# Attention with one ring of three PSUM bank pairs for maxima and scores, and value products two key tiles at a time

## The chip, the cores and the metric

The kernel runs on one core of one Trainium2 chip. The metric is the device time of one launch in microseconds (us); the kernel before takes 1826.92 us (median of 3 runs, 1826.49 to 1831.88). A change of up to 0.3% is counted as no change.

## The reference

What is computed, for 16 samples of `x[16, 256, 512]`:

```python
Q, K, V = (einsum('oc,bct->bto', W, x) in 16 heads of 16)       # per sample, 512 positions
att = softmax(mask(Q K^T / 4 + b))                                # 512 x 512 for each of 16 heads
y   = att V                                                       # [512, 256] per sample, transposed back
gate, up = split(y' @ ternary(w_gate_up).T)                       # 2 x 2048 wide
h   = rms_norm(silu(gate) * up)
out = x + h @ ternary(w_proj).T
```

The ternary weights have one scale per group of 64 elements. All products are at float32 precision: q and k are split into a leading and a remaining part, so that one product with three 16-row parts (and rows for bias, shift and maximum) gives a score.

## The kernel before

`attention()` handles the 16 samples ("batches") one after the other, then `feed_forward()` does the rest. The five engines run instruction streams written out by hand; semaphores tie them together. A batch has 32 units: 4 steps (a step is a group of 4 heads, `NG` = 4) of 8 units (`UNITS` = 8). Three stages of three different groups share each unit `j` of step `st`:

- **Maxima** of the group `s` of this step. TensorE makes two score tiles of 128 queries x 512 keys, one for an odd and one for an even head (`max_bank`, L730 to L737), each in its own bank of `mx_ps`. VectorE takes the maximum of each bank (`tensor_reduce`, L554). The two matmuls stand at the start and at the end of a unit, and each waits until the maximum before the last is done (`max_done`), since there are two banks.
- **Scores and exponentials** of the group `s - 2`: two matmuls (L705) fill a bank pair of `sc_ps[j % 2]`, keys on partitions; ScalarE takes the exponential of the pair, 128 x 1024, in one instruction (L459). The matmuls wait for the exponential two units back.
- **Value products** of the group `s - 2` or `s - 3` (`values`, L739 to L749): per key tile `k`, four matmuls of 32 columns side by side, recorded as eight. They stand at the end of units 0, 2, 4 and 6 of a step, one key tile each.

The odd and the even head of a pair sit on partitions 64 and up, and 0 and up. The matmul weights of one are on other rows of the array than those of the other.

Some units carry a further turn of TensorE, put behind the value products: a transpose of the finished maxima (units 0, 8, 16, 24 of the batch; L645), q and k projections of the next batch (units 3, 6, 10, 13; six matmuls, L630), its v projections (21, 27; twelve, L639), and transposes of the results (20, 23, 25, 26; L649). They all use the one bank `misc`, so each waits for the copy of the one before. VectorE also copies k (L542), finishes the results (L563, L565) and handles the scales of the ternary weights (L570 to L583); ScalarE copies q, v and maxima, splits and casts. GpSimd splits, SyncE issues all transfers. On each engine the order is that of the program text.

PSUM has eight banks: four in `sc_ps`, two in `mx_ps`, and `av_ps` and `misc`.

Of the kernel before, what the change touches and what calls it, by code (L numbers as in the profile page):

```python
# [30 lines left out]
CT, TT = C // P, T // P  # L31
UNITS = 2 * TT
AV_LAG = 4
# [18 lines left out]

CHUNKS = 3
WG = T // QUANT


def wait(eng, sem, value, passed=None):

    if isinstance(value, int) and value <= 0:
        return
    eng.wait_ge(sem, value)  # L63
    if passed is not None and not isinstance(value, int):
        eng.sem_inc(passed, 1)


def attention(nc, x, mask, wq, wk, wv, b, w_gate_up, w_proj, parts_d, bias_d, y_d, wgu_d, wp_d, gu_n, qk_even, gu_in):
    with ExitStack() as ctx:
# [39 lines left out]
        wq1 = sb("wq1", [P, CHUNKS, T], BF16)  # L109
        wq2 = sb("wq2", [P, CHUNKS, T], BF16)  # L110

        sc_ps = [ctx.enter_context(nc.psum_tensor(f"sc_ps{i}", [P, 2, T], F32)) for i in range(2)]
        mx_ps = [ctx.enter_context(nc.psum_tensor(f"mx_ps{i}", [P, T], F32)) for i in range(2)]
        av_ps = ctx.enter_context(nc.psum_tensor("av_ps", [P, T], F32))
        misc = ctx.enter_context(nc.psum_tensor("misc", [P, T], F32))

# [293 lines left out]
        def _(act):  # L410
# [39 lines left out]
                wait(act, max_split, group)  # L450
                act.activation(max_f[:, :], misc[0:GH * TT, 0:P], ACT.Copy, scale=1.0 / SHIFT).then_inc(max_copied, 1)

            def exps(group, j):
                unit = UNITS * group + j
                k, half = j // 2, j % 2
                wait(act, scored, unit + 1)
                if half == 0:
                    wait(act, av_done, TT * (group - 1) + k + 1)
                act.activation(probs[:, k, 2 * half:2 * half + 2, :], sc_ps[j % 2][:, :, :], ACT.Exp).then_inc(exp_done, 1)  # L459

            def copy_av(group, g):
                wait(act, av_done, TT * group + TT)
# [10 lines left out]
            def step(batch, par, st, turns, exp_group, av_group):  # L473
                for j in range(UNITS):
                    unit = UNITS * st + j
                    kind, i = turns.get(unit - 1, (None, None))
                    if j == AV_LAG - 1 and av_group is not None:
                        copy_av(av_group, (st + 1) % NG)
                    if kind == "max":
                        copy_max(4 * batch + i)  # L480
                    if exp_group is not None:
                        exps(exp_group, j)
                    if kind == "qk":
                        if i < 2:
                            copy_q(batch + 1, i)
                        lead(batch + 1, i)
                    if kind == "v":
                        copy_v(batch + 1, 1 - par, i)
                    if unit == 0 and 3 in turns:
                        lead_x(batch + 1)  # L490
                    if turns and unit in CAST_AT:
                        n = CAST_AT.index(unit)
                        cast_w(batch, n // 3, n % 3)
# [15 lines left out]
        def _(dve):  # L509
# [35 lines left out]
            copy_k(0, 0, 0, 2)  # L545
            copy_k(0, 0, 0, 3)

            def max_bank(s, par, i):
                n = GH * TT * s + i
                c = GP * TT * (i % 2) + i // 2  # L550
                wait(dve, max_scored, n + 1)
                if i == 0:
                    wait(dve, max_turned, s - 1)
                dve.tensor_reduce(out=neg_max[:, par, c:c + 1], in_=mx_ps[i % 2][:, :], axis=AX.X, op=ALU.max,  # L554
                                  negate=True).then_inc(max_done, 1)

            def y_tile(batch, i, bank=misc):
                n = TT * batch + i
# [28 lines left out]
            def body(batch, half, par, first, last):  # L587
                turns = turns_of(first, last)
                for unit in range(NG * UNITS):
                    st, j = unit // UNITS, unit % UNITS  # L590
                    s = 4 * batch + st
                    max_bank(s, st % 2, 2 * j)
                    kind, i = turns.get(unit - 1, (None, None))
                    if kind == "qk" and i >= 2:
                        copy_k(batch + 1, half + par, 1 - par, i)
                    if unit - 1 in SUM_AT:
                        scale_w(batch, SUM_AT.index(unit - 1))
                    max_bank(s, st % 2, 2 * j + 1)
                    if unit - 1 in SUM_AT:
                        limit_w(batch, SUM_AT.index(unit - 1))  # L600
                    if unit in COMPARE_AT:
                        compare_w(batch, COMPARE_AT.index(unit))
                    if unit in SUM_AT:
                        sum_w(batch, SUM_AT.index(unit))
                    if turns.get(unit, (None,))[0] == "y":
                        y_tile(batch - 1, turns[unit][1])

            bodies(dve, body)
            for i in range(TT):
                y_tile(NB - 1, i, (misc, *mx_ps, misc)[i])  # L610

        @block.tensor
        def _(pe):
# [27 lines left out]
                last.then_inc(v_ready, 1)  # L641

            def turn_max(group, par):
                wait(pe, max_done, GH * TT * group + GH * TT)
                pe.transpose(misc[0:GH * TT, 0:P], neg_max[:, par, :], ident[:, :]).then_inc(max_turned, 1)  # L645

            def turn_y(i, bank=misc):
# [27 lines left out]
            def step(batch, half, par, st, turns, previous, exp, av, with_max, first=False):  # L675

                s = 4 * batch + st
                if with_max:
                    if first and st == 0:
                        pe.wait_ge(shift_in, 128)  # L680
                    wait(pe, qkx_in[par][st], 16 * LOADS * (half + 1))

                def probs_times_v():

                    a = j - AV_LAG
                    lag = 3 if a < 0 else 2
                    if a % 2 == 0 and (av if a < 0 else exp):
                        values(s - lag, (st - lag) % NG, par if st >= lag else 1 - par, a % UNITS // 2,
                               batch if st >= lag else batch - 1)

                for j in range(UNITS):
                    k, hh = j // 2, j % 2
                    if with_max:
                        max_bank(s, par, st, 2 * j)
                    if exp:
                        group, g = s - 2, (st + 2) % NG
                        gpar = par if st >= 2 else 1 - par
                        unit = UNITS * group + j
                        if j == 0:
                            wait(pe, max_in, 64 * group + 64)  # L700
                        wait(pe, exp_done, unit - 1)
                        pair = GP * g + hh
                        for odd in (1, 0):
                            rows = slice(HALF * odd, HALF * odd + ROWS)
                            last = pe.matmul(sc_ps[j % 2][:, odd, :], qk[gpar][rows, 1, pair, P * k:P * k + P],  # L705
                                             qk[gpar][rows, 0, pair, :], start=True, stop=True)
                        last.then_inc(scored, 1)
                    if with_max:
                        max_bank(s, par, st, 2 * j + 1)
                    probs_times_v()  # L710
                    if UNITS * st + j not in turns:
                        continue
                    kind, i = turns[UNITS * st + j]
                    after(*previous)
                    if kind == "max":
                        turn_max(4 * batch + i, (st - 1) % 2)
                        previous = ("max", batch, i)
                    elif kind == "qk":
# [12 lines left out]
            def max_bank(s, par, st, i):  # L731

                odd, pair, q = i % 2, GP * st + i // (2 * TT), i // 2 % TT
                rows = slice(HALF * odd, HALF * odd + ROW_MAX)
                wait(pe, max_done, GH * TT * s + i - 1)
                pe.matmul(mx_ps[i % 2][:, :], qk[par][rows, 0, pair, P * q:P * q + P],  # L736
                          qk[par][rows, 1, pair, :], start=True, stop=True).then_inc(max_scored, 1)  # L737

            def values(group, g, par, k, batch):  # L739

# [26 lines left out]
            for i in range(TT):  # L767
                if i == TT - 1:
                    after("y", NB - 1, 0)
                turn_y(i, (misc, *mx_ps, misc)[i])  # L770


def feed_forward(nc, x, y_d, wp_d, out, gu_n, gu_in):
# [374 lines left out]
```

## Time and profile before

| | |
|---|---|
| median of 3 runs | 1826.92 us |
| profiled execution | 1825.99 us, its span 1824.2 us |
| attention | up to about 1081 us of the span |
| feed-forward | from about 1088 us |
| TensorE, matmuls | 1666.2 us busy (91%) |
| VectorE | 1007.9 us (55%), of it L554: 662.1 us in 1024 instructions |
| ScalarE | 995.9 us (55%), of it L459: 521.6 us in 512 instructions |
| granted TensorE clock, mean | 0.979 of full |

The busy time of TensorE is that of modelled, pipelined matmuls, and holds their latency too. A row of the timeline gives the start of a group of like instructions in a row, the time from the first start to the last end, engine, line, operation, output and inputs, their number, and in brackets how long the engine stood idle before it and who ended that. VectorE instructions that follow each other overlap by some 0.04 us in the record.

### The profile page before, as it was taken

Reading aid. Unit: us, or ns where it says so; the run is one execution under the profiler, and the core shown is the slowest. Engines: PE = TensorE matmul, PEld = TensorE weight load, DVE = VectorE, ACT = ScalarE, POOL = GpSimd, SP = SyncE. Lnnn points to the kernel's source line nnn. Section 1 sums busy time; section 2 is a strip of 40 time slices with the busy share of each in tenths; the row PEclk is TensorE's granted clock in tenths of the full one; section 3 lists DMA queues with packets and bytes.
Section 4 is the critical chain, followed back from the end, with each engine's and each line's share of the span. In section 5 each row is a group of like instructions: output and inputs, shape, how many; then the busy total and the mean of one; then the engine's idle time right before and its main releaser. Section 6 shows DMA issues by size and latency. Waiting matters only on the chain. (4 is left out here: it accounts for less than half of the span.)

```text
span 1824.2 us, 28917 instructions
## 1 busy us (share of the span) xinstructions
PE 1666.2 (91%) x8524; PEld 1011.7 (55%) x8524; DVE 1007.9 (55%) x1709; ACT 995.9 (55%) x1453; POOL 605.1 (33%) x594
## 2 busy tenths in 40 slices
PE   4799899989989998999899879999999999999997
PEld 3334334334333343433343237888888888888886
DVE  1568777777877877787778834232323232323232
ACT  2267776777777767667767765333333343433332
POOL 2144334334333433343244212333333332324221
PEclk9789999999999999999999999999999999999999
DMA  4443444344344434543443322001111010101010
GB/s 140 111 130 94 136 134 132 100 135 139 110 123 128 145 91 129 148 118 113 125 127 103 121 89 79 24 16 55 32 38 46 23 46 23 46 23 46 0 47 23
DMA packets 108223, 159.08 MB, mean 87 GB/s; under 512 B 14576, under 2 KB 46064, under 8 KB 108176
## 3 DMA queue, kind: packets, MB, share of 16 engines
q1 hardware_dynamic: 108176, 158.49, 29.0%
q8 instruction: 25, 0.41, 0.1%
q14 instruction: 22, 0.18, 0.0%
HBM read 100.43 MB, written 56.69 MB: 86 GB/s over the span
## 5 line engine op out<-in xcount | busy, mean ns | idle before, releaser
L554 DVE TENSOR_REDUCE neg_max<-mx_ps 128x1 f32<-128x512 f32 x1024 | 662.1, 685 | 231.1 <-PE mx_ps L736 229.5
L459 ACT ACTIVATE probs<-sc_ps 128x1024 f32<-128x1024 f32 x512 | 521.6, 1021 | 249.9 <-PE sc_ps L705 248.0
L942 POOL TENSOR_TENSOR ssq<-ssq,sq 128x512 f32<-128x512 f32 x120 | 167.8, 1398 | 451.8 <-ACT sq L990 451.8
L1018 DVE TENSOR_TENSOR h<-up_ps,silu 128x512 f32<-128x512 f32 x128 | 88.5, 692 | 412.7 <-PE up_ps L1087 341.8
L736 PE MATMUL mx_ps<-qk_even 50*128 50x512 f32 x512 | 226.7, 496 | 64.7 <-DVE neg_max L554 49.7
L746 PE MATMUL av_ps<-probs,vx 128*32 128x512 f32 x2048 | 275.4, 610 | 0.2
L736 PE MATMUL mx_ps<-qk_odd 50*128 50x512 f32 x512 | 221.2, 475 | 49.0 <-DVE neg_max L554 48.7
L988 ACT ACTIVATE hh<-h 128x512 fp32r<-128x512 f32 x128 | 80.9, 632 | 255.1 <-DVE h L1018 255.1
L736 PEld LDWEIGHTS mx_ps<-qk_even 50*128 50x128 f32 x512 | 89.3, 193 | 212.7 <-DVE neg_max L554 173.5
L358 POOL TENSOR_TENSOR parts<-qk_f,parts 128x512 fp32r<-128x512 f32 x64 | 81.9, 1279 | 362.9 <-ACT parts L432 362.9
L1087 PE MATMUL gate_ps<-yh,wgu 128*128 128x512 f32 x512 | 199.3, 389 | 1.4 <-POOL power L931 1.4
L1075 PE MATMUL out_ps<-wp,hh 128*128 128x512 f32 x512 | 200.1, 391 | 0.4 <-DVE hl L1022 0.4
L1075 PE MATMUL out_ps<-wp,hl 128*128 128x512 f32 x512 | 199.3, 389 | 0.0
L1087 PE MATMUL gate_ps<-yl,wgu 128*128 128x512 f32 x512 | 199.2, 389 | 0.0
L1087 PE MATMUL up_ps<-yh,wgu 128*128 128x512 f32 x512 | 199.2, 389 | 0.0
L1087 PE MATMUL up_ps<-yl,wgu 128*128 128x512 f32 x512 | 199.2, 389 | 0.0
L736 PEld LDWEIGHTS mx_ps<-qk_odd 50*128 50x128 f32 x512 | 86.9, 187 | 195.4 <-DVE neg_max L554 176.1
L705 PE MATMUL sc_ps<-qk_even 52*128 52x512 f32 x512 | 183.0, 459 | 0.0
L982 ACT ACTIVATE silu<-gate_ps 128x512 f32<-128x512 f32 x128 | 76.7, 599 | 193.9 <-PE gate_ps L1087 193.9
L705 PE MATMUL sc_ps<-qk_odd 52*128 52x512 f32 x512 | 172.7, 447 | 1.1 <-ACT probs L459 1.0
L1022 DVE TENSOR_TENSOR hl<-h,hh 128x512 fp32r<-128x512 f32 x128 | 88.6, 692 | 87.9 <-ACT hh L988 87.9
L1087 PEld LDWEIGHTS gate_ps<-yh,wgu 128*128 128x128 f32 x512 | 96.1, 188 | 21.5 <-POOL power L931 1.5
(95 smaller groups left out, 2194.1 us busy)
## 6 DMA issues: line engine op xcount, KB each, us to landing
parts_d<-parts SPq DMA_DIRECT2D x128, 256.0 KB
qk_even<-parts_d SPq DMA_DIRECT2D x128, 128.0 KB
qk_odd<-parts_d SPq DMA_DIRECT2D x128, 128.0 KB
xs<-in_x_dram SPq DMA_DIRECT2D x16, 512.0 KB, 3.4
qk_even<-parts_d SPq DMA_DIRECT2D x128, 64.0 KB
wf<-in_L_ffn_w_gate_up_dram SPq DMA_DIRECT2D x32, 256.0 KB, 2.8
qk_odd<-parts_d SPq DMA_DIRECT2D x128, 64.0 KB
y_d<-y_s SPq DMA_DIRECT2D x16, 512.0 KB, 3.0
```

Of the source, the lines that this page charges most:

```text
L358: pool.tensor_tensor(parts[:, slot, 1, :], qk_f[:, slot, :], parts[:, slot, 0, :], ALU.subtract).then_inc(qk_split, 1)
L459: act.activation(probs[:, k, 2 * half:2 * half + 2, :], sc_ps[j % 2][:, :, :], ACT.Exp).then_inc(exp_done, 1)
L554: dve.tensor_reduce(out=neg_max[:, par, c:c + 1], in_=mx_ps[i % 2][:, :], axis=AX.X, op=ALU.max, negate=True).then_inc(max_done, 1)
L705: last = pe.matmul(sc_ps[j % 2][:, odd, :], qk[gpar][rows, 1, pair, P * k:P * k + P], qk[gpar][rows, 0, pair, :], start=True, stop=True)
L736: pe.matmul(mx_ps[i % 2][:, :], qk[par][rows, 0, pair, P * q:P * q + P], qk[par][rows, 1, pair, :], start=True, stop=True).then_inc(max_sc ...
L746: last = pe.matmul(av_ps[32 * h:32 * h + 32, :], vx[:, par, k, GH * g + h, :], probs[:, k, h, :], start=(k == 0), stop=(k == TT - 1), tile ...
L942: pool.tensor_tensor(ssq[:, par, :], ssq[:, par, :], sq[:, f % 2, :], ALU.add).then_inc(ssq_done, 1)
L988: act.activation(hh[:, f % 2, :], h[:, f % 2, :], ACT.Copy).then_inc(hh_done, 1)
L1018: dve.tensor_tensor(h[:, f % 2, :], up_ps[f % 2][:, :], silu[:, f % 2, :], ALU.mult).then_inc(h_done, 1)
L1022: dve.tensor_tensor(hl[:, f % 2, :], h[:, f % 2, :], hh[:, f % 2, :], ALU.subtract).then_inc(hl_done, 1)
L1075: last = pe.matmul(out_ps[i][:, :], part[:, f % 2, P * i:P * i + P], wp[:, f, :], start=(f == 0 and part is hh), stop=(f == FT - 1 and par ...
L1087: last = pe.matmul(bank[f % 2][:, :], wgu[:, k, col + P * f:col + P * f + P], part[:, par, k, :], start=(k == 0 and part is yh), stop=(k = ...
```

## The change

`sc_ps` and `mx_ps` become one ring of three bank pairs. Every use in the order of the program (maxima of unit 0, scores of unit 0, maxima of unit 1, ...) takes the next pair. A batch has 64 uses, two batches 128, which three does not divide; so one place is left out in every second batch (`RING_SKIP`). The two maximum matmuls of a unit now stand together ahead of the scores and fill one pair, and VectorE takes both maxima in one instruction over 128 x 1024. `slot_free` waits for whoever used the pair last: maxima of a unit wait for the exponential of two units back, scores wait for the maxima of the unit before. Value products are made for two key tiles at a time, at units 2 and 6 of a step. `limit_w` moves one unit later on VectorE.

```diff
+RING = 3
+RING_SKIP = 2 * NG * UNITS + 2 * 28
+def ring_slot(par, unit, side):
+    place = 2 * NG * UNITS * par + 2 * unit + side
+    return (place + (place >= RING_SKIP)) % RING
...
-        sc_ps = [ctx.enter_context(nc.psum_tensor(f"sc_ps{i}", [P, 2, T], F32)) for i in range(2)]
-        mx_ps = [ctx.enter_context(nc.psum_tensor(f"mx_ps{i}", [P, T], F32)) for i in range(2)]
+        ring = [ctx.enter_context(nc.psum_tensor(f"ring{i}", [P, 2, T], F32)) for i in range(RING)]
...
-                act.activation(probs[:, k, 2 * half:2 * half + 2, :], sc_ps[j % 2][:, :, :], ACT.Exp).then_inc(exp_done, 1)
+                act.activation(probs[:, k, 2 * half:2 * half + 2, :], ring[slot][:, :, :], ACT.Exp).then_inc(exp_done, 1)
...
-                dve.tensor_reduce(out=neg_max[:, par, c:c + 1], in_=mx_ps[i % 2][:, :], axis=AX.X, op=ALU.max,
-                                  negate=True).then_inc(max_done, 1)
+                dve.tensor_reduce(out=neg_max[:, st_par, :].rearrange("p (o c) -> p c o", o=2)[:, j, :],
+                                  in_=ring[slot][:, :, :], axis=AX.X, op=ALU.max, negate=True).then_inc(max_done, 1)
...
-                    max_bank(s, st % 2, 2 * j)
+                    max_pair(s, st % 2, j, ring_slot(par, unit, 0))
                     kind, i = turns.get(unit - 1, (None, None))
                     if kind == "qk" and i >= 2:
                         copy_k(batch + 1, half + par, 1 - par, i)
                     if unit - 1 in SUM_AT:
                         scale_w(batch, SUM_AT.index(unit - 1))
-                    max_bank(s, st % 2, 2 * j + 1)
-                    if unit - 1 in SUM_AT:
-                        limit_w(batch, SUM_AT.index(unit - 1))
+                    if unit - 2 in SUM_AT:
+                        limit_w(batch, SUM_AT.index(unit - 2))
...
-                    a = j - AV_LAG
-                    lag = 3 if a < 0 else 2
-                    if a % 2 == 0 and (av if a < 0 else exp):
-                        values(s - lag, (st - lag) % NG, par if st >= lag else 1 - par, a % UNITS // 2,
-                               batch if st >= lag else batch - 1)
+                    if j not in (2, 6):
+                        return
+                    lag = 3 if j == 2 else 2
+                    if av if j == 2 else exp:
+                        for k in ((2, 3) if j == 2 else (0, 1)):
+                            values(s - lag, (st - lag) % NG, par if st >= lag else 1 - par, k,
+                                   batch if st >= lag else batch - 1)
...
-                        max_bank(s, par, st, 2 * j)
+                        slot_free(batch, par, UNITS * st + j, 0)
+                        max_pair(par, st, j)
...
-                        wait(pe, exp_done, unit - 1)
+                        slot_free(batch, par, UNITS * st + j, 1)
...
-                    if with_max:
-                        max_bank(s, par, st, 2 * j + 1)
...
+            def slot_free(batch, par, unit, side):
+                user = last_user(batch, par, unit, side)
+                if user is not None:
+                    passed = NG * UNITS * batch + unit - user[1] + 1
+                    if user[0] == 0:
+                        wait(pe, max_done, passed)
+                    else:
+                        wait(pe, exp_done, passed - 2 * UNITS)
```

TensorE in the last step of batch 0, units 4 to 6, before (`mx_ps` are maxima, `sc_ps` scores, `av_ps` value products; in brackets what an instruction waits for):

```order
L746 MATMUL av_ps<-probs,vx 32x512 [waits v_copied,av_copied,exp_done]
L746 MATMUL av_ps<-probs,vx 32x512 x3
L736 MATMUL mx_ps<-qk_even 128x512 [waits max_done]
L705 MATMUL sc_ps<-qk_even 128x512 [waits exp_done]
L705 MATMUL sc_ps<-qk_even 128x512
L736 MATMUL mx_ps<-qk_even 128x512 [waits max_done] x2
L705 MATMUL sc_ps<-qk_even 128x512 [waits exp_done]
L705 MATMUL sc_ps<-qk_even 128x512
L736 MATMUL mx_ps<-qk_even 128x512 [waits max_done]
L746 MATMUL av_ps<-probs,vx 32x512 [waits exp_done]
L746 MATMUL av_ps<-probs,vx 32x512 x3
```

And now, units 5 and 6 of the same step (L774 are maxima, L734 scores, L785 value products):

```order
L774 MATMUL ring<-qk_even 128x512 [waits exp_done]
L774 MATMUL ring<-qk_even 128x512
L734 MATMUL ring<-qk_even 128x512 [waits max_done]
L734 MATMUL ring<-qk_even 128x512
L774 MATMUL ring<-qk_even 128x512 [waits exp_done]
L774 MATMUL ring<-qk_even 128x512
L734 MATMUL ring<-qk_even 128x512 [waits max_done]
L734 MATMUL ring<-qk_even 128x512
L785 MATMUL av_ps<-probs,vx 32x512 [waits v_copied,av_copied,exp_done]
L785 MATMUL av_ps<-probs,vx 32x512 x3
L785 MATMUL av_ps<-probs,vx 32x512 [waits exp_done]
L785 MATMUL av_ps<-probs,vx 32x512 x3
```

The value products of unit 4 have moved behind the scores of unit 6, next to that unit's own, and the two maxima of a unit stand ahead of its scores.

VectorE in batch 0 from unit 10 on, before (L554 maxima, L570 to L583 weight scales, L542 the copy of k):

```order
L570 TENSOR_REDUCE wabs<-wmag 128x8 [waits w_cast]
L554 TENSOR_REDUCE neg_max<-mx_ps 128x1 [waits max_scored]
L542 SCALAR_TENSOR_TENSOR qk_f<-misc,mask_b 128x512 [waits mask_in1,qk_split,qk_ready]
L575 TENSOR_SCALAR wscale<-wabs 128x8 [waits w_sum]
L554 TENSOR_REDUCE neg_max<-mx_ps 128x1 [waits max_scored]
L579 TENSOR_SCALAR wlimit<-wscale 128x8 [waits w_scale]
L554 TENSOR_REDUCE neg_max<-mx_ps 128x1 [waits max_scored] x4
L583 TENSOR_TENSOR wbig<-wmag,wlimit 128x512 [waits w_limit]
```

And now (L580 maxima, L596 to L609 weight scales, L570 the copy of k):

```order
L596 TENSOR_REDUCE wabs<-wmag 128x8 [waits w_cast]
L580 TENSOR_REDUCE neg_max<-ring 128x2 [waits max_scored]
L570 SCALAR_TENSOR_TENSOR qk_f<-misc,mask_b 128x512 [waits mask_in1,qk_split,qk_ready]
L601 TENSOR_SCALAR wscale<-wabs 128x8 [waits w_sum]
L580 TENSOR_REDUCE neg_max<-ring 128x2 [waits max_scored]
L605 TENSOR_SCALAR wlimit<-wscale 128x8 [waits w_scale]
L580 TENSOR_REDUCE neg_max<-ring 128x2 [waits max_scored]
L609 TENSOR_TENSOR wbig<-wmag,wlimit 128x512 [waits w_limit]
```

One maximum instruction of two columns stands where two of one column stood, and the copy of k comes behind both maxima of its unit.

## Rows read from the trace of the kernel before

**Rows 1.** Windows: start:end, length, busy time (x instructions) per engine, granted clock, DMA.

```profile
500.00:700.00 200.00, 180.22 (x1025) 78.32 (x1024) 153.32 (x270) 142.90 (x194) 75.05 (x82) 0.98 0.43 127
```

**Rows 2.** Groups by line: count, then busy us, mean ns of one, idle before them.

```profile
L554 DVE TENSOR_REDUCE neg_max<-mx_ps 128x1 f32<-128x512 f32 x1024 | 662.1, 685 | 231.1 <-PE mx_ps L736 229.5
L459 ACT ACTIVATE probs<-sc_ps 128x1024 f32<-128x1024 f32 x512 | 521.6, 1021 | 249.9 <-PE sc_ps L705 248.0
...
L1018 DVE TENSOR_TENSOR h<-up_ps,silu 128x512 f32<-128x512 f32 x128 | 88.5, 692 | 412.7 <-PE up_ps L1087 341.8 <-issue 70.9
...
L432 ACT ACTIVATE parts<-qk_f 128x512 fp32r<-128x512 f32 x64 | 40.3, 630 | 26.1 <-DVE qk_f L542 14.5 <-DMA parts_d<-parts 7.2
...
L565 DVE TENSOR_TENSOR y_s<-misc,rsum 128x256 f32<-128x256 f32 x62 | 26.3, 424 | 2.1
```

**Rows 3.** Timeline, VectorE and TensorE matmuls, two units with one value block.

```profile
501.85 2.57 DVE L554 TENSOR_REDUCE neg_max<-mx_ps 128x1 f32<-128x512 f32 x4 [0.85 <-PE mx_ps L736]
...
502.60 0.49 PE L736 MATMUL mx_ps<-qk_odd 50*128 50x512 f32 x1 [0.54 <-DVE neg_max L554]
...
503.19 0.50 PE L736 MATMUL mx_ps<-qk_odd 50*128 50x512 f32 x1
...
503.62 1.06 PE L746 MATMUL av_ps<-probs,vx 128*32 128x512 f32 x8
...
504.62 0.50 PE L736 MATMUL mx_ps<-qk_odd 50*128 50x512 f32 x1
...
505.15 0.69 DVE L554 TENSOR_REDUCE neg_max<-mx_ps 128x1 f32<-128x512 f32 x1 [0.73 <-PE mx_ps L736]
```

**Rows 4.** Timeline, the same engines, unit 6: value block and q projection.

```profile
511.83 0.51 PE L630 MATMUL misc<-xh,w_h 128*128 128x512 f32 x1
...
513.43 0.50 PE L736 MATMUL mx_ps<-qk_odd 50*128 50x512 f32 x1
...
513.96 0.69 DVE L554 TENSOR_REDUCE neg_max<-mx_ps 128x1 f32<-128x512 f32 x1 [2.33 <-PE mx_ps L736]
```

**Rows 5.** Timeline, SyncE: the result's store, once per batch.

```profile
373.92 0.43 SPq L317 DMA_DIRECT2D y_d<-y_s  x1
437.63 0.43 SPq L317 DMA_DIRECT2D y_d<-y_s  x1
500.09 0.44 SPq L317 DMA_DIRECT2D y_d<-y_s  x1
563.94 0.43 SPq L317 DMA_DIRECT2D y_d<-y_s  x1
```

**Rows 6.** Timeline, TensorE, the end of the last value products.

```profile
1078.07 2.25 PE L746 MATMUL av_ps<-probs,vx 128*32 128x512 f32 x16
1078.18 1.02 ACT L459 ACTIVATE probs<-sc_ps 128x1024 f32<-128x1024 f32 x1 [0.18 <-PE sc_ps L705]
```

**Rows 7.** Timeline, first units of batch 0, maxima alone, then a projection.

```profile
53.58 1.29 DVE L554 TENSOR_REDUCE neg_max<-mx_ps 128x1 f32<-128x512 f32 x2 [0.28 <-PE mx_ps L736]
...
60.91 1.29 DVE L554 TENSOR_REDUCE neg_max<-mx_ps 128x1 f32<-128x512 f32 x2 [2.89 <-PE mx_ps L736]
```

**Rows 8.** Windows, columns as in rows 1: around two falls of the clock.

```profile
402.90:406.40 3.50, 3.00 (x20) 1.14 (x16) 3.50 (x8) 2.62 (x4) 1.28 (x1) 1.00 0.26 95
406.40:409.80 3.40, 3.24 (x13) 0.64 (x13) 1.24 (x3) 1.64 (x4) 0.60 (x2) 0.50 0.37 95
...
522.30:525.80 3.50, 2.42 (x16) 0.64 (x12) 3.24 (x7) 3.06 (x4) 1.26 (x1) 1.00 0.08 29
525.80:529.20 3.40, 3.40 (x13) 2.28 (x10) 2.49 (x4) 1.57 (x3) 0.03 (x1) 0.51 0.29 66
...
88.90:95.20 6.30, 5.69 (x18) 3.22 (x17) 4.98 (x8) 4.99 (x7) 4.53 (x6) 0.50 0.33 91
```

**Rows 9.** Timeline, half clock: maxima and scores without value products.

```profile
90.81 0.79 PE L736 MATMUL mx_ps<-qk_even 50*128 50x512 f32 x1 [0.24 <-DVE neg_max L554]
...
92.38 0.79 PE L736 MATMUL mx_ps<-qk_even 50*128 50x512 f32 x1 [0.18 <-DVE neg_max L554]
```

More of the change, by code:

```diff
@@ L54, with last_user @@
 WG = T // QUANT
+RING = 3
[3 more added lines that the diff above has]
+    return (place + (place >= RING_SKIP)) % RING
+def last_user(batch, par, unit, side):
+    slot, back, u, p, s = ring_slot(par, unit, side), 0, unit, par, side
+    while True:
+        if s == 0:
+            s, u, back = 1, u - 1, back + 1
+            if u < 0:
+                u, p = u + NG * UNITS, 1 - p
+        else:
+            s = 0
+        if isinstance(batch, int):
+            at = NG * UNITS * batch + unit - back
+            if at < 0:
+                return None
+            if (s == 1 and at < 2 * UNITS) or (s == 0 and at >= NG * UNITS * NB):
+                continue
+        if ring_slot(p, u, s) == slot:
+            return s, back
 def wait(eng, sem, value, passed=None):
@@ L451, in copy_max, with exps @@
                 act.activation(max_f[:, :], misc[0:GH * TT, 0:P], ACT.Copy, scale=1.0 / SHIFT).then_inc(max_copied, 1)
-            def exps(group, j):
+            def exps(group, j, slot):
                 unit = UNITS * group + j
@@ L481, in step @@
                     if exp_group is not None:
-                        exps(exp_group, j)
+                        exps(exp_group, j, ring_slot(par, unit, 1))
                     if kind == "qk":
@@ L546, in _, with max_pair @@
             copy_k(0, 0, 0, 3)
[L548 to L552, printed above, removed]
+            def max_pair(s, st_par, j, slot):
+                wait(dve, max_scored, UNITS * s + j + 1)
+                if j == 0:
                     wait(dve, max_turned, s - 1)
-                dve.tensor_reduce(out=neg_max[:, par, c:c + 1], in_=mx_ps[i % 2][:, :], axis=AX.X, op=ALU.max,
-                                  negate=True).then_inc(max_done, 1)
+                dve.tensor_reduce(out=neg_max[:, st_par, :].rearrange("p (o c) -> p c o", o=2)[:, j, :],
+                                  in_=ring[slot][:, :, :], axis=AX.X, op=ALU.max, negate=True).then_inc(max_done, 1)
             def y_tile(batch, i, bank=misc):
@@ L609, in _ @@
             for i in range(TT):
-                y_tile(NB - 1, i, (misc, *mx_ps, misc)[i])
+                y_tile(NB - 1, i, (misc, ring[0][:, 0, :], ring[0][:, 1, :], misc)[i])
         @block.tensor
@@ L643, in turn_max @@
             def turn_max(group, par):
-                wait(pe, max_done, GH * TT * group + GH * TT)
+                wait(pe, max_done, UNITS * group + UNITS)
                 pe.transpose(misc[0:GH * TT, 0:P], neg_max[:, par, :], ident[:, :]).then_inc(max_turned, 1)
@@ L700, in step @@
                             wait(pe, max_in, 64 * group + 64)
-                        wait(pe, exp_done, unit - 1)
+                        slot_free(batch, par, UNITS * st + j, 1)
+                        slot = ring_slot(par, UNITS * st + j, 1)
                         pair = GP * g + hh
@@ L704, in step @@
                             rows = slice(HALF * odd, HALF * odd + ROWS)
-                            last = pe.matmul(sc_ps[j % 2][:, odd, :], qk[gpar][rows, 1, pair, P * k:P * k + P],
+                            last = pe.matmul(ring[slot][:, odd, :], qk[gpar][rows, 1, pair, P * k:P * k + P],
                                              qk[gpar][rows, 0, pair, :], start=True, stop=True)
                         last.then_inc(scored, 1)
-                    if with_max:
-                        max_bank(s, par, st, 2 * j + 1)
                     probs_times_v()
@@ L729, in step, with max_pair @@
                 return previous
[L731 to L737, printed above, removed]
+            def slot_free(batch, par, unit, side):
[4 more added lines that the diff above has]
+                        wait(pe, max_done, passed)
+                    else:
+                        wait(pe, exp_done, passed - 2 * UNITS)
+            def max_pair(par, st, j):
+                pair, q = GP * st + j // TT, j % TT
+                slot = ring_slot(par, UNITS * st + j, 0)
+                for odd in (1, 0):
+                    rows = slice(HALF * odd, HALF * odd + ROW_MAX)
+                    last = pe.matmul(ring[slot][:, odd, :], qk[par][rows, 0, pair, P * q:P * q + P],
+                                     qk[par][rows, 1, pair, :], start=True, stop=True)
+                last.then_inc(max_scored, 1)
             def values(group, g, par, k, batch):
@@ L769, in _ @@
                     after("y", NB - 1, 0)
-                turn_y(i, (misc, *mx_ps, misc)[i])
+                turn_y(i, (misc, ring[0][:, 0, :], ring[0][:, 1, :], misc)[i])
 def feed_forward(nc, x, y_d, wp_d, out, gu_n, gu_in):
```

## The prediction

> **What bounds the kernel now.** I read the windows first, then the groups by line, then the timeline of one batch, TensorE beside VectorE, and last the granted clock. In the attention's steady stretch no engine is full: of 200 us VectorE is busy 153.3 (77%), ScalarE 142.9, and TensorE's 180.2 hold latencies [rows 1]. VectorE's maxima stand idle 231.1 us before them, 229.5 of it for TensorE [rows 2]. The timeline shows why, in a cycle of two units [rows 3]. VectorE takes four maxima in 2.57 us, 0.643 each. TensorE must wait for a free bank at 502.60, gets its next at 503.19, does a value block at 503.62, and can begin the next maximum only at 504.62, 1.00 us later. VectorE ran dry at 504.42 and starts at 505.15, idle for 0.73. So the two take turns: VectorE holds TensorE in the units without a value block, TensorE holds VectorE in those with one. The rule is: when TensorE is taken away for X behind a unit, VectorE's next maximum starts X + 1.03 us after the maximum that released the unit (503.13, from 501.85 and two maxima, to 505.15 is 2.02, with X = 1.00), and 1.29 of that is covered by the two maxima still in its queue. Idle is X - 0.26. With a q projection behind the value block X is 1.00 + 1.60 (511.83 to 513.43), which gives 2.34, and the row says 2.33 [rows 4]. A batch takes 62.46 us, or 63.7 to 63.9 [rows 5]; the longer ones hold a fall of TensorE's clock, below. The feed-forward part is not touched.
>
> **VectorE's maxima.** Per unit two instructions at 0.643 become one over 1024 elements. The trace has no such reduction. From below: a product of 256 elements takes 424 ns and one of 512 takes 692 [rows 2], so 512 more elements are 536 ns and the pair is 0.643 + 0.536 = 1.18 us. Bounds: 1.29, if nothing fixed is saved, and 0.98, which is ScalarE's 1.021 for the same 128 x 1024 less an overlap of 0.04. I take 1.18, the slope of the engine's own rows: 0.11 saved per unit, 32 units, 3.4 us per batch.
>
> **The wait for the pair.** The scores of a unit now wait for the whole maximum of the unit before, and only one maximum instruction is then ahead in VectorE's queue. The chain is the same: 0.06 from release to the matmul, 0.43 to the next work of TensorE, X, 0.54 until VectorE can start. It starts X + 1.03 after the release, covered by 1.18 instead of 1.29: idle is X - 0.15. While nothing comes between, the next pair of maxima is ready about 0.98 us after the release (0.11, then 0.33 for the scores, then 0.54), within 1.18, so VectorE runs through.
> The Trainium skill has a rule against this part: "Perfetto Trace Analysis", Optimizing Scalar/DVE Operations, advises breaking up instructions where VectorE isn't saturated but makes gaps on other engines. VectorE is at 77%. By that rule alone the change loses the cover just worked out; by the same section's rule on larger operations it gains the saved 0.11 a unit.
>
> **Value products in pairs of key tiles.** Two blocks cost X = 2.00 now, at two places. Together they cost at most 2.00 and at least 1.06 + 0.85 - 0.06 = 1.85, if the second streams directly behind the first. The only two blocks next to each other last 2.25 [rows 6], but the second of them waited for the exponential that began at 1078.18 and took 1.02, so they bound nothing. I take 1.85, since no other work stands between them.
> Per four plain units: before 8 x 0.643 + 2 x 0.74 = 6.62; now 4 x 1.18 + 1.70 = 6.42. With a q projection beside the values 1.60 is added to both sums, so the gain stays 0.20. Eight such rounds: -1.6 us per batch.
>
> **What takes it back.** In units 20 to 27 VectorE has work of its own (results, two scale steps), behind which a single value block of 1.00 is hidden wholly. A pair of 1.85 at units 22 and 26 is not: I take 0.6 us each, +1.2 per batch (bounds 0 and 1.7). ScalarE: the maxima of a unit wait for the exponential of two units back, so late exponentials reach VectorE directly. That happens at units 8 to 10, where a copy and a lead (0.63, [rows 2]) and casts stand between exponentials: four instructions of 1.02, 0.6, 0.63 and 1.02 make 3.3 us against two maxima of 2.4 and a slack of some 0.5. I take +0.4. Sum over a steady batch: -1.6 + 1.2 + 0.4 = 0, bounds -3 and +2.5 from the above.
>
> **The first batch.** Its first 16 units have maxima alone, at 1.57 us per unit with half the clock, and each of four projections leaves VectorE idle for 2.89 [rows 7]. With three pairs for maxima alone VectorE should run through at 1.18, with two pairs ahead when a projection comes: 16 x 0.39 + 4 x 2.2 = 15 us at best. The transfers that bring q, k and maxima can set the pace instead; I take 9, bounds 3 and 15. The end, where ScalarE is full, I put at 0.
>
> **TensorE's clock.** This decides. In the steady part the granted clock falls to 0.50 about once in two batches, and such a batch takes 1.4 us longer (63.85 against 62.46, [rows 5]), so now some 8 falls. Ahead of a fall TensorE was waiting: matmuls 2.42 of 3.50 us busy before 525.8, 3.00 of 3.50 before 406.4, with maxima and scores held by VectorE and at most one value block [rows 8]. From 88.9 to 95.2, with maxima and scores held by VectorE and no value products, it stays at 0.50 throughout, TensorE's rows busy 5.69 of 6.30 [rows 8, 9]. Now a value block comes in every cycle of 3.3 us, so maxima and scores are alone for 2.3 us at most. After the change every cycle of 6.4 us has 6.42 - 1.85 = 4.6 us with maxima and scores alone, at one matmul burst of about 0.7 to 0.8 us per 1.18: less work of TensorE than stood ahead of either fall. There are eight such stretches in a batch (a bit shorter where a projection cuts in). I take a fall behind a third of them, 2.5 per batch or 37 in 15 batches. The bounds are 8 in all, as now, and five per batch. Each costs 1.4 us, as now: the value pair behind it runs at half speed. (37 - 8) x 1.4 = +41 us.
> The Trainium skill says the like in "TensorE: Matmul & The Clock Gate", A second HAM failure mode: cycling through PSUM banks can leave TensorE with small idle times so often that its clock swings between its levels. Rows 8 agree as far as the falls of now go. The same notes also advise ("Perfetto Trace Analysis", Matmul Optimizations) matmuls back to back in batches, which value blocks in pairs do; by that the clock would rather gain, the first rival.
>
> **The sum.** Against the profiled execution of 1825.99 us (0.9 below the median, which lies nearer the middle of three runs): 15 steady batches 0, first batch -9, clock +41: 1858 us.
>
> **Rivals.**
> - *The clock holds* (the other side). Maxima and scores now come in pairs on both halves of the array's rows, and the value pairs are long busy stretches; if these keep the clock up, nothing is left of the +41. With falls as now: 1826 - 9 = 1817; with none, 1817 - 8 x 1.4 = 1806; with the steady batch at its lower bound, below 1800. For it: before, many cycles of the same mean work pass without a fall. Against it: the mean stays but its spread doubles, and the rows ahead of falls. It decides at 9 / 1.4 = 6 falls more than now; below that the change is faster. Chance 0.32.
> - *A moderate fall rate*, under one per batch, which cancels the first batch's gain: 1821 to 1832. Chance 0.10.
> - *The reduction over two banks saves nothing* (1.29): 0.11 more per unit in the some 20 units that VectorE paces, 2.2 us per batch, +33, or value pairs at 2.00, +1.2 per batch, +18. Without more falls 1835 to 1850. For it: the trace has no reduction of this length; against it: the slope of other operations. Chance 0.08.
> - *Many falls*, four to five per batch: (67 - 8) x 1.4 = +83, 1900. Chance 0.08.
> - *The ring does not free banks as it says*, since scores and maxima wait for each other: then idle before maxima grows on ScalarE. In a steady batch ScalarE is busy 71% [rows 1], so this is rare; it is in the bounds.
>
> My forecast, two to three falls per batch, has a chance of 0.42, and alone a range of 1835 to 1880. The range for 8 in 10 takes in the first rival down to 1802 and the fourth in part: 1802 to 1888. A measurement of this kernel tells 0.3% (5.5 us) from no change. Faster by more: 0.32 and a little of the second, 0.33. Within: 0.09. Slower: 0.42 + 0.08 + 0.08, 0.58.
>
> **What would show it.** The mean granted clock: about 0.95 over the span if I am right (37 falls of some 3.4 us at half), 0.98 or more if the first rival holds. Windows of one steady batch: falls behind stretches without value products. The new reduction at 1.22 us mean, 512 of them; their idle before, about 0.5 us per unit, with ScalarE's exponentials a small part of who ended it. Two value blocks in 1.9 us. The first 16 units in some 26 us instead of 35. A steady batch without a fall of 62 to 63 us. The forecast is wrong if the clock stays at 0.98, or if such a batch is under 60 or over 65 us.

## The result and the profile after

The changed kernel takes 1949.09 us (median of 4 runs, 1947.02 to 1951.43) against 1827.6 us before (median of 4 runs): a ratio of 1.0661, 95% interval 1.0639 to 1.0682. It is slower by 121 us, outside the predicted range of 1802 to 1888.

The page of the profiled execution of the changed kernel, its first part, its row of the granted clock (40 slices, tenths of full speed) and three of its groups:

```profile
span 1946.6 us, 27573 instructions
...
PE 1717.2 (88%) x8524; PEld 1017.6 (52%) x8524; DVE 988.4 (51%) x1197; ACT 989.9 (51%) x1453; POOL 604.9 (31%) x594
...
PEclk8788888888898888878788878999999999999999
...
L580 DVE TENSOR_REDUCE neg_max<-ring 128x2 f32<-128x1024 f32 x512 | 611.0, 1220 | 339.0 <-PE ring L774 336.1
L487 ACT ACTIVATE probs<-ring 128x1024 f32<-128x1024 f32 x512 | 518.1, 1018 | 305.0 <-PE ring L734 303.1
L785 PE MATMUL av_ps<-probs,vx 128*32 128x512 f32 x2048 | 341.8, 800 | 0.1
```

The row of the granted clock on the page of the kernel before, to compare:

```profile
PEclk9789999999999999999999999999999999999999
```

The joined maximum takes 1220 ns, 611 us in all instead of 662 [rows 2], so VectorE has less to do. But it stands idle 339 us before its maxima instead of 231, and still for TensorE. TensorE's value matmuls, unchanged in number and shape, are busy 341.8 us instead of 275.4 and average 800 ns instead of 610. A small part of that can be the second block of a pair queueing behind the first; most is the clock. The clock reads 7 or 8 in all but one of the 25 slices of the attention part (a slice is 48.7 us), where the kernel before reads 9 in all but two.

The windows of the changed kernel (start:end, length, busy time (x instructions) per engine, granted clock, DMA), a steady stretch, a fall and a stretch at full clock:

```profile
500.00:700.00 200.00, 169.82 (x911) 70.57 (x903) 132.17 (x151) 123.01 (x169) 68.58 (x74) 0.86 0.37 113
...
644.90:648.30 3.40, 2.56 (x11) 1.02 (x11) 3.36 (x5) 2.74 (x5) 0.72 (x2) 1.00 0.23 42
648.50:651.90 3.40, 3.40 (x18) 0.55 (x10) 0.47 (x1) 1.62 (x3) 3.24 (x4) 0.50 0.29 106
657.80:659.80 2.00, 2.00 (x20) 0.45 (x18) 1.99 (x3) 1.57 (x3) 1.88 (x2) 1.00 0.66 203
```

And the timeline of the changed kernel around that fall, TensorE and VectorE (start, duration of the group, engine and line, in brackets idle before it and who ended it):

```profile
645.35 3.62 DVE L580 TENSOR_REDUCE neg_max<-ring 128x2 f32<-128x1024 f32 x3
...
647.89 0.50 PE L734 MATMUL ring<-qk_even 52*128 52x512 f32 x2 [0.26 <-DVE neg_max L580]
648.32 3.54 PE L785 MATMUL av_ps<-probs,vx 128*32 128x512 f32 x16
...
651.79 0.54 PE L774 MATMUL ring<-qk_even 50*128 50x512 f32 x2
...
652.36 2.36 DVE L580 TENSOR_REDUCE neg_max<-ring 128x2 f32<-128x1024 f32 x2 [3.39 <-PE ring L774]
...
657.92 1.92 PE L785 MATMUL av_ps<-probs,vx 128*32 128x512 f32 x16
...
659.77 0.50 PE L774 MATMUL ring<-qk_even 50*128 50x512 f32 x2
```

From 644.9 to 648.3 VectorE is full with maxima (3.36 of 3.40 us) and TensorE has short pairs between its waits, 2.56 of 3.40 us busy. Then the pair of value blocks begins, and the clock is at 0.50 for just that time: the pair takes 3.54 us, and VectorE stands for 3.39. The same pair at full clock takes 1.92, and TensorE's next work begins 1.85 after its start. So the clock falls behind the light stretch and hits the heavy one. Most of that trace is like this: of the 60 falls between 175 and 1060 us, 50 begin with no value product in the 3 us before them, and 50 of the 98 value pairs there take over 3 us, 46 under 2.1.

A pair at full clock, with nothing else beside it on VectorE:

```profile
576.22 1.92 PE L785 MATMUL av_ps<-probs,vx 128*32 128x512 f32 x16
578.07 0.50 PE L774 MATMUL ring<-qk_odd 50*128 50x512 f32 x2
...
578.61 1.23 DVE L580 TENSOR_REDUCE neg_max<-ring 128x2 f32<-128x1024 f32 x1 [1.75 <-PE ring L774]
```

Even then VectorE stands for 1.75 us; at half clock it was 3.39.

By the stores of the results, as in [rows 5], a steady batch takes 71.97 us (mean of 13, first store at 175.38, last of these at 1110.93) instead of 62.97. The clock record has in those 13 batches 4.9 falls and 21.2 us at half clock per batch, before 0.46 falls and 1.6 us. The first store comes at 175.38 instead of 186.13, so the first batches are 11 us faster. 15 batches of +9.0 less 11 make +124, about the whole difference.

### The profile page after: what moved, and what is told of

It reads as the page before. It is cut to its first block and busy times, and to the rows that moved or that the text cites. A ratio compares the mean times of both kernels' runs of the same rounds, so it can differ in the third digit from the quotient of the medians.

```text
span 1946.6 us, 27573 instructions
## 1 busy us (share of the span) xinstructions
PE 1717.2 (88%) x8524; PEld 1017.6 (52%) x8524; DVE 988.4 (51%) x1197; ACT 989.9 (51%) x1453; POOL 604.9 (31%) x594
## 5 line engine op out<-in xcount | busy, mean ns | idle before, releaser
L580 DVE TENSOR_REDUCE neg_max<-ring 128x2 f32<-128x1024 f32 x512 | 611.0, 1220 | 339.0 <-PE ring L774 336.1
L487 ACT ACTIVATE probs<-ring 128x1024 f32<-128x1024 f32 x512 | 518.1, 1018 | 305.0 <-PE ring L734 303.1
L785 PE MATMUL av_ps<-probs,vx 128*32 128x512 f32 x2048 | 341.8, 800 | 0.1
L734 PE MATMUL ring<-qk_even 52*128 52x512 f32 x512 | 128.7, 498 | 73.2 <-DVE neg_max L580 72.0
L734 PE MATMUL ring<-qk_odd 52*128 52x512 f32 x512 | 125.9, 492 | 68.9 <-DVE neg_max L580 65.8
L785 PEld LDWEIGHTS av_ps<-probs,vx 128*32 128x32 f32 x2048 | 64.5, 132 | 169.7 <-issue 138.7
L774 PE MATMUL ring<-qk_even 50*128 50x512 f32 x512 | 127.9, 501 | 21.5 <-DMA qk_even<-parts_d 17.2
L774 PE MATMUL ring<-qk_odd 50*128 50x512 f32 x512 | 129.1, 500 | 5.6 <-ACT probs L487 4.1
L734 PEld LDWEIGHTS ring<-qk_even 52*128 52x128 f32 x512 | 53.3, 204 | 130.0 <-DVE neg_max L580 111.7
L734 PEld LDWEIGHTS ring<-qk_odd 52*128 52x128 f32 x512 | 52.0, 200 | 125.6 <-DVE neg_max L580 105.6
```

The source lines that it names most:

```text
L487: act.activation(probs[:, k, 2 * half:2 * half + 2, :], ring[slot][:, :, :], ACT.Exp).then_inc(exp_done, 1)
L580: dve.tensor_reduce(out=neg_max[:, st_par, :].rearrange("p (o c) -> p c o", o=2)[:, j, :], in_=ring[slot][:, :, :], axis=AX.X, op=ALU.max, ...
L734: last = pe.matmul(ring[slot][:, odd, :], qk[gpar][rows, 1, pair, P * k:P * k + P], qk[gpar][rows, 0, pair, :], start=True, stop=True)
L774: last = pe.matmul(ring[slot][:, odd, :], qk[par][rows, 0, pair, P * q:P * q + P], qk[par][rows, 1, pair, :], start=True, stop=True)
L785: last = pe.matmul(av_ps[32 * h:32 * h + 32, :], vx[:, par, k, GH * g + h, :], probs[:, k, h, :], start=(k == 0), stop=(k == TT - 1), tile ...
```

## Experiments

Theory A: value products in pairs leave long stretches in which TensorE has only the short pairs that VectorE paces; behind these the clock falls. Rival B: the ring ties the engines closer, with or without value pairs. "Falls per batch" and "a steady batch" below are means over 13 batches of the profiled run, from the first store of a result to the fourteenth; a mean clock is that of the profiled run.

**The ring with single value blocks.** All of the change but the last part:

```diff
-                    if j not in (2, 6):
-                        return
...
-                        for k in ((2, 3) if j == 2 else (0, 1)):
+                    a = j - AV_LAG
+                    lag = 3 if a < 0 else 2
+                    if a % 2 == 0 and (av if a < 0 else exp):
```

> The changed kernel (ring of three pairs, one maximum over two banks), but with the value products one key tile at a time at units 0, 2, 4 and 6 of a step, as before. Theory A (the clock: value products in pairs leave 4.6 us with maxima and scores alone, and the clock falls there): falls return to about one in two batches, mean clock 0.97 or more, a steady batch of 61 to 63 us, total 1795 to 1820 us, faster than before. Rival B (the ring itself: a unit's scores wait for the whole maximum of the unit before, and TensorE and VectorE take turns more closely, with or without value pairs): clock under 0.93, total over 1870 us.

Measured: 1794.91 us, 0.9821 of before (0.9804 to 0.9838), at the lower end of A's range. Its page has

```profile
L580 DVE TENSOR_REDUCE neg_max<-ring 128x2 f32<-128x1024 f32 x512 | 613.2, 1220 | 223.5 <-PE ring L772 223.4
```

and its windows

```profile
500.00:700.00 200.00, 168.44 (x1047) 72.64 (x1039) 155.01 (x178) 146.05 (x201) 75.28 (x83) 1.00 0.42 123
```

The clock holds (0.15 falls per batch), a steady batch is 61.80 us, VectorE idles 223.5 us, 115 less than in the changed kernel. The matmuls are the same 8524 in both kernels. TensorE is busy 168.4 of 200 us here with full clock, and 169.8 in the changed kernel with 0.86; the second figure holds matmuls stretched by the half clock, so it is less work (2.8 batches in 200 us against 3.2). What differs by the edit is only how that work is spread. B falls. This version is faster than both.

**The kernel before with value products in pairs.** The reverse: only the placing of the value blocks is changed, in the kernel before.

> The kernel before (two banks for maxima, two pairs for scores, two maximum instructions per unit), but with the value products for two key tiles at units 2 and 6 of a step. Theory A: the clock falls five or more times per batch, mean clock 0.90 to 0.92, total 1920 to 1965 us. Rival B: mean clock 0.96 or more, total 1820 to 1850 us.

Measured: 1967.56 us, 1.0746 (1.0710 to 1.0783), mean clock 0.906, 5.0 falls per batch, a steady batch 71.58 us; just above A's range. The placing of the value blocks alone does the harm, in either structure of banks.

**A filler.** In the changed kernel:

```diff
                 slot = ring_slot(par, UNITS * st + j, 0)
+                if j not in (2, 6):
+                    pe.matmul(ring[slot][:, 1, :], w_h[:, 2, 0, 0:P], w_h[:, 0, :, :].rearrange("p k c -> p (k c)"),
+                              start=True, stop=True)
```

> The changed kernel with one more matmul of 128 rows and 512 columns, ahead of the maxima in the six units of a step without value products (its result is overwritten): 384 matmuls of 0.23 us, 88 us of TensorE's time added. Theory A: TensorE is idle there anyway, the clock falls less often (mean 0.94 or more), and the kernel with more work is faster: 1840 to 1900 us. Rival B: what is added lies on the chain between the engines, 1949 to 2010 us. If the clock falls as often in spite of the filler, A's account of what keeps it up is incomplete.

Measured: 1899.08 us, 1.0400 (1.0377 to 1.0423), 50 us faster than the changed kernel though 384 matmuls are added. Mean clock 0.972, in the steady part:

```profile
500.00:700.00 200.00, 184.06 (x1001) 80.81 (x997) 136.13 (x155) 128.43 (x177) 67.00 (x74) 0.95 0.39 113
```

1.4 falls per batch, each batch 68.73 us. The clock is the cause and not only a companion: work that does nothing pays for itself by it. It also tells which of the two stretches brings the fall. The value pairs are as heavy as before and only the stretches between them are fuller, and 4.9 falls become 1.4. So what brings a fall is the light stretch and not the heavy pair by itself.

**The filler with single value blocks**, to price the filler.

> The ring with single value blocks and the same filler as in the run with the changed kernel (one matmul of 128 rows and 512 columns ahead of the maxima in six of eight units, overwritten). The clock is up in both, so the difference between the two is the price of value products in pairs at a held clock. Theory A (pairs cost only through the clock): 1880 to 1910 us, within 1.5% of the 1899 us of the pairs with filler; the filler alone then costs some 100 us over 1795. Rival C (pairs also cost directly, since one maximum instruction covers less of a long absence of TensorE than two short ones): 1830 to 1870 us.

Measured: 1861.68 us, 1.0189 (1.0166 to 1.0211). This is within rival C's range and below A's; mean clock 0.982, no fall in the steady batches of 65.81 us. So the filler costs 67 us where the clock is up. Pairs against single blocks, both with filler, are 1899 - 1862 = 37 us, 2.9 us per steady batch, and the pairs' clock (0.95) isn't fully held: with the filler beside them, 2.9 is the upper bound of what pairs cost by their length alone. Rival C is right that they cost something directly.

The traces narrow it down. Take the eight rounds of four units of a batch, from the maxima of unit 2 to those of unit 6 and so on, and only those rounds that no half-clock stretch touches (batches 3 to 13, counted from 0). With filler their means sum to 66.7 us with pairs and 65.9 with single blocks. In the changed kernel four of the eight rounds occur so, two to seven times each, and sum to 30.6 us; the same four take 30.4 with single blocks. By this estimate pairs cost at most 0.8 us per batch by their length, and the rest is clock.

**The filler at a third of the dose**, only where `j in (0, 4)`.

> The changed kernel with value pairs and the filler matmul only at units 0 and 4 of a step, in the middle of each stretch of maxima and scores alone: 128 fillers instead of 384. At the full dose the filler cost 67 us where the clock was up already and took the half-clock time from 389 to 109 us. Theory A: half-clock time between the two, 200 to 350 us, and a total between 1899 and 1949 us or a little below 1899, since the filler's own cost is a third (22 us). If the clock falls as often as without filler: 1949 to 1975 us.

Measured: 1936.85 us, 1.0601 (1.0584 to 1.0619), 12 us below the changed kernel. Time at half clock over the whole record: 389 us without filler, 333 at a third, 109 at the full dose. Both figures are in A's ranges, but the falls per batch are as many as without filler (4.9), only somewhat shorter (18.0 us at half clock per batch instead of 21.2). The dose works in the direction of A, by little: one matmul in the middle of a light stretch seldom keeps the clock up.

**Value blocks in adjacent units**, at units 2, 3, 6 and 7.

> The changed kernel with the value products of a pair parted by one unit: key tiles at units 2, 3, 6 and 7 of a step, one each (the copy of the results of a group one unit later on ScalarE). Stretches with maxima and scores alone are then some 3.5 us long, between 2.3 (single blocks, clock up) and 4.6 us (pairs, clock down). Theory A: the clock falls less often than with pairs, mean clock 0.92 to 0.97, total 1800 to 1890 us. If the clock depended on the mean work of TensorE alone, it would be as with pairs or as with single blocks: 1949 or 1795 us.

Measured: 1819.47 us, 0.9961 (0.9944 to 0.9978), mean clock 0.952, 1.8 falls and 8.7 us at half clock per steady batch, which takes 63.91. Between single blocks and pairs, as A has it. The batches follow a pattern of four (60.4, 66.2, 64.7, 64.7 us), and those of 60.4 are the ones without a fall: at full clock this order is faster than single blocks, whose batches without a fall take 61.6. It also prices a fall: 63.91 - 60.4 = 3.5 us by 1.8 falls, 2.0 us each.

**Two maximum instructions per unit** in the ring with single blocks.

> The kernel with single value blocks and the ring, but VectorE takes each bank's maximum in an instruction of its own (1.29 us per unit instead of 1.18). It prices the joined maximum: up to 3.4 us per batch where VectorE paces, less where TensorE is away. Theory A: 15 to 50 us slower than the same kernel with the joined maximum, clock 0.97 or more. Rival B: clock as low as with the joined maximum.

Measured: 1834.58 us, 1.0032 (1.0007 to 1.0058); 40 us above the version with the joined maximum, in A's range, though the mean clock of 0.965 is just under the 0.97 that A named. A steady batch takes 64.35 instead of 61.80, with 0.7 falls instead of 0.15. Its eight rounds at full clock sum to 62.6 us against 61.7, so some 0.9 us per batch (14 us of the 40) is the joined maximum itself, and the larger part is clock again. The ring alone gains nothing over the kernel before; only with the joined maximum does it pay.

**Single value blocks at odd units.**

> The ring with single value blocks at units 1, 3, 5 and 7 of a step (the copy of a group's results one unit earlier on ScalarE). Each absence of TensorE is covered by one maximum, about 0.15 us beyond its chain, so absences apart from each other cost less than together; at odd units six of the projections and results meet a value block, at even ones four, and four transposes of maxima. Theory A: clock as with even units, total 1785 to 1805 us. Rival: odd units put value blocks and projections together at 3, 13, 21 and 27, leave stretches of three units, and the clock falls: over 1830 us.

Measured: 1807.35 us, 0.9906 (0.9882 to 0.9930), mean clock 0.978, a batch 62.76 us: 12 us slower than even units and 2 above A's range. The clock is as A has it; that absences of TensorE cost less there didn't show. Why odd units are slower was not followed up.

**Value blocks and turns between maxima and scores.** The call of `probs_times_v()` and the turns move ahead of `slot_free(..., 1)`.

> The ring with single value blocks at the same units, but value products and turns stand between the maxima and the scores of their unit instead of behind the scores. TensorE then does them in the time in which the scores wait for VectorE anyway, and VectorE has two pairs of maxima ahead. Theory A (TensorE and VectorE take turns, in the order of the program): idle before a maximum falls by some 0.5 us per value block, a steady batch of 54 to 59 us instead of 61.8, mean clock 0.98 or more, total 1690 to 1760 us. Rival D: the scores come later and ScalarE, which must finish two units ahead of the maxima, takes VectorE's place: 1780 us or more, with ScalarE as the one that TensorE's maxima wait for.

Measured: 1850.88 us, 1.0143 (1.0087 to 1.0198), mean clock 0.982 in the profiled run and 0.961 to 0.987 over the four. Rival D holds. The waits of that kernel (engine and line, whom it waited for, us in total, times, longest):

```profile
DVE neg_max L580 <- PE ring L771: 212.8, 317, 22.4
...
PEld ring L771 <- ACT probs L487: 143.5, 141, 1.2
...
PE ring L771 <- ACT probs L487: 90.3, 141, 0.9
```

Of TensorE's maxima 141 wait up to 0.9 us for an exponential of ScalarE, 90.3 us in all, against 8 in the changed kernel ("ACT probs" before L774: 4.1 and 3.7). Scores that come 1 us later make exponentials late, and in the ring the maxima need the pair of two units back. VectorE's idle time before its maxima is no longer for it, 212.8 us against 223.4 in the version with the value blocks behind the scores. It now also waits for other late work: 30.6 us for ScalarE's casts before `wabs` (L596), and 65.7 instead of 44.6 for the transposed results before `rsum` (L589). The clock is held in the steady part, so these batches of 65.57 us are longer by waits and not by falls:

```profile
500.00:700.00 200.00, 159.51 (x1004) 67.83 (x1004) 147.78 (x167) 137.85 (x190) 75.31 (x81) 1.00 0.42 123
```

**Only the turns between maxima and scores.**

> The ring with single value blocks behind the scores, as in the run of 1794.9 us, but the turns (projections, transposes) stand between the maxima and the scores of their unit. The run with everything there showed that moving all value blocks makes every second pair of maxima wait for ScalarE; turns are only 14 in a batch and ScalarE has 29% idle to catch up. Theory A: absences of TensorE at units 6, 10, 20 and 26 are parted in two, each covered once, 2 to 5 us per batch: 1730 to 1775 us. Rival D: ScalarE's lateness is passed on, 1790 to 1830 us.

Measured: 1868.23 us, 1.0217 (1.0183 to 1.0251), 73 us slower than with the turns behind. D's direction, beyond its range (1790 to 1830), and with falls that neither theory named: the mean clock is 0.934, with 1.5 falls and 13 us at half clock per batch. So single value blocks alone do not keep the clock up. The weight loads of TensorE's maxima wait 112.1 us for ScalarE here, 15.0 with the turns behind; the maximum matmuls themselves show no such wait, so lateness of ScalarE is seen less directly than in the run before. Ahead of the fall at 541.1 TensorE waited 1.58 and 1.07 us for VectorE. How much of the 73 us is lateness and how much is clock was not parted.

## Why the prediction was wrong

The mechanism and the sign were forecast: slower, by the clock, behind the stretches with maxima and scores alone. The size was off by more than a factor of three, +121 instead of +32 us, and the range did not hold it.

- *The maximum of a pair*, 1.18 us apart, bounds 0.98 and 1.29: right. One takes 1.22 us, two 2.36 and three 3.62, so they start 1.14 to 1.20 apart.
- *Idle is X - 0.15*, value pair X = 1.85: right. The pair's next work begins 1.85 after it (657.92 to 659.77), and VectorE is idle for 1.75 behind such a pair (row at 578.61) where the rule gives 1.70. Where VectorE has work of its own beside the pair, 0.6 was taken; the trace has 0.53 before the maximum at 660.32. In the version with single blocks, a block with the transposed maxima (X = 1.21) leaves VectorE idle for 1.10 where the rule gives 1.06.
- *A steady batch without falls 62.5 us*: no run shows such a batch. From the single blocks' 61.80 it lies between that, if pairs cost nothing by their length, and 64.7, with the 2.9 from the two filler runs. With the 0.8 from the rounds at full clock it is some 62.6. The forecast is borne out as far as this estimate goes.
- *The first batch -9*: 11 by the first store. Right, and for the reason given: its first 16 units take 24.3 us instead of 36.2.
- *Falls of the clock, 2.5 per batch*: this step failed. "I take a fall behind a third of them" was a choice, without a row behind it, where the bounds ran from none more to five; 4.9 came, at the upper bound. By the prediction's own words every one of the eight new stretches holds less work of TensorE than stood ahead of either fall of now (2.42 and 3.00 of 3.50 us, [rows 8]). The argument asked for a fall behind most of them. The comparison was itself rough: the stretch ahead of the fall at 648.5 has 2.56 of 3.40 us, which lies between those two. Over all falls it does hold: in the 3 us ahead of one TensorE is busy 1.9 us on average in the changed kernel, 2.3 in the kernel before.
- *1.4 us for each*: mis-sized too. It was the price of a fall in the order before, where it hit a mix of work. The prediction said that a fall would now run over the value pair, and kept the old price. It covers the pair: 3.54 instead of 1.92 us, 1.6 more, and VectorE's idle time grows by as much (3.39 instead of 1.75). A steady batch is 10.2 us longer than with single blocks, 71.97 against 61.80. Of that at least 7.3 (10.2 - 2.9) and at most all are clock, by 4.9 - 0.15 = some 4.7 falls: 1.5 to 2.2 us each, together 110 to 153 us in 15 batches where I had 41. With the 0.8 for the length of pairs it is 2.0 each, the same price that the run with adjacent units gives.
- *The rivals*: the first (the clock holds) had 0.32 and fell, and so did the moderate fall rate (0.10). Of "many falls" the count was right, and it had 0.08; with the price of 1.4 it still gave 1900. "The reduction saves nothing" fell.
- *"The ring does not free banks as it says"*: rightly put aside for this order. The last experiments show that it bites as soon as scores come later.

The Trainium skill's account that was cited ("TensorE: Matmul & The Clock Gate", A second HAM failure mode), of a clock that swings between its two levels while TensorE idles for short times between groups of matmuls, agrees with the runs as far as it goes: 4.9 falls per batch, with TensorE idle for 0.26 us before the scores at 647.89. Such short idle times alone don't decide it, as the version with single blocks has them too (0.84 us before the scores at 502.43) with 0.15 falls. The Trainium skill's advice on matmuls back to back in batches ("Perfetto Trace Analysis", Matmul Optimizations) didn't hold here in its plain reading: two heavy blocks back to back made the rest lighter, 1949 against 1795 us.

## What to carry to other kernels

Spread TensorE's heavy blocks evenly over the stretches in which another engine paces it; joining them saves 0.15 us a pair and can cost the clock. Where a change makes TensorE's work more uneven, look at the granted clock first, take a fall behind most of the stretches that look lighter than those ahead of falls in the present trace (here 4.9 of 8), and price it at the doubling of whatever stands behind. The busy time of TensorE by the record does not carry over from one order of matmuls to another: with value pairs in the kernel before, it is 2.5 of 3 us ahead of a fall, and the falls are as many as at 1.9 in the changed kernel. So an experiment that fills or parts the light stretches is worth more than the comparison. Try the parts of a change apart: here the ring with the joined maximum was worth -1.8%, the value products in pairs, alone in the kernel before, +7.5%.

## What the runs showed of the hardware

Two kernels with the same matmuls and almost the same busy time of TensorE, 168.4 and 169.8 of 200 us, had a clock of 1.00 and 0.86 in that stretch. An order that keeps TensorE busy only 159.5 of 200 us, with value blocks between maxima and scores, had a clock of 1.00 as well. And 384 matmuls whose result is never used, put into the light stretches, made a kernel faster by 50 us; where the clock was up already the same 384 cost 67 us. A maximum over two banks, 128 x 1024, takes 1220 ns where one over 128 x 512 takes 685. Value blocks take TensorE away for 1.00 us singly and for 1.85 us in a pair.
